# Graph attention: the scoring of the coming block one place later in each block's turn

**Profiler page.** One profiled execution on the slowest core, in us unless ns is written; L12 is line 12 of the kernel. 1 busy time (PEld: TensorE's weight loads), 2 busy tenths in 40 slices (PEclk: granted clock), 3 DMA queues, 4 the chain that ended last, 5 costly groups with the idle time before them and its releaser, 6 DMA issues. The chain is left out here.

```text
span 3873.5 us, 62556 instructions
## 1 busy us (share of the span) xinstructions
PE 2909.5 (75%) x11557; PEld 1920.9 (50%) x11603; DVE 2986.0 (77%) x6089; ACT 2099.4 (54%) x4716; POOL 2135.7 (55%) x2219
## 2 busy tenths in 40 slices
PE   4788865555577777777764777774389999999798
PEld 3677743333345555556543445442135555555556
DVE  8999855555465999999886788787669999999545
ACT  2799933333323556656314667662227777777321
POOL 2777757777756666666405777771015555555100
PEclk9999977777788999999886887787699999999899
DMA  4003023333424666666514445453236666666501
GB/s 144 7 13 45 23 81 102 105 102 103 100 64 156 198 193 196 195 191 198 119 45 118 125 128 130 124 131 32 79 114 187 185 185 185 185 187 185 140 0 33
DMA packets 286537, 468.38 MB, mean 121 GB/s; under 512 B 103465, under 2 KB 191887, under 8 KB 286329
## 3 DMA queue, kind: packets, MB, share of 16 engines
q0 software_dynamic: 127360, 355.00, 32.5%
q1 hardware_dynamic: 141637, 88.68, 8.9%
q10 hardware_dynamic: 17470, 23.95, 1.8%
HBM read 425.87 MB, written 41.87 MB: 121 GB/s over the span
## 5 line engine op out<-in xcount | busy, mean ns | idle before, releaser
L2083 POOL DMA_INDIRECT x_nodes<-dst_table,m_idx x440 | 424.7, 965 | 540.0 <-ACT m_idx L2091 243.9
L1321 POOL DMA_INDIRECT l_gathered<-value_key_table,l_idx x448 | 450.0, 1004 | 231.8 <-issue 130.8
L1321 POOL DMA_INDIRECT l_gathered<-xl_table,l_idx x448 | 425.3, 949 | 266.1 <-issue 130.7
L1799 PE MATMUL l_ps_sums<-l_values,l_is_lane 128*128 128x257 f32 x880 | 326.2, 534 | 247.4 <-ACT l_values L1775 247.2
L1187 POOL DMA_INDIRECT l_gathered<-h_table,l_idx x440 | 417.2, 948 | 166.8 <-issue 112.3
L2187 PE MATMUL m_ps_sums<-x_nodes 128*128 128x512 f32 x880 | 451.7, 595 | 6.2 <-ACT x_nodes L2114 3.2
L1460 PE MATMUL l_ps_sums<-l_values,l_is_lane 128*128 128x272 f32 x896 | 343.6, 521 | 126.8 <-DVE sums L1595 60.2
L2174 PE MATMUL m_ps_hidden<-src_parts,m_lane_is 128*128 x880 | 428.2, 568 | 1.4 <-ACT m_attr_turned L2120 1.4
L554 PE MATMUL ps_place<-place_chunks,place_lanes 128*128 128x440 f32 x1664 | 366.6, 376 | 68.1 <-ACT place_chunks L523 40.3
L1595 DVE TENSOR_TENSOR sums<-sums,l_ps_sums 128x264 f32 (+1 forms) x896 | 376.5, 420 | 48.6 <-PE l_ps_sums L1460 17.9
L1460 PE MATMUL l_ps_sums<-x_nodes 128*128 128x264 f32 x896 | 281.5, 429 | 155.3 <-DVE sums L1595 76.0
(11 more groups left out here) (347 smaller groups left out, 6077.2 us busy)
## 6 DMA issues: line engine op xcount, KB each, us to landing
l_lane_row<-lane_rows_a SPq DMA_DIRECT2D x224, 128.0 KB, 3.6
m_lane_row<-lane_rows SPq DMA_DIRECT2D x88, 160.0 KB, 3.5
l_gathered<-value_key_table,l_idx POOLq DMA_INDIRECT x448, 3.9
l_gathered<-xl_table,l_idx POOLq DMA_INDIRECT x448
l_gathered<-h_table,l_idx POOLq DMA_INDIRECT x440
x_nodes<-dst_table,m_idx POOLq DMA_INDIRECT x440, 3.7
x_table<-x_nodes ACTq DMA_DIRECT2D x2, 3328.0 KB, 12.8
value_key_table<-p_slots SPq DMA_DIRECT2D x26, 256.0 KB, 2.0
```

The source lines that it names most:

```text
L1321: pool.indirect_dma_start(gathered[:, c, j, :], None, table, bass.IndirectOffsetOnAxis(idx[:, c, j:j + 1], 0))\
L1799: nc.tensor.matmul(ps_sums[:, G * u + j, 0:width], is_lane[:, u, j, :], values[:, u, j, :], start=True, stop=True).then_inc(s_sums, 1)
L2083: pool.indirect_dma_start(gathered[:, c, :], None, table, bass.IndirectOffsetOnAxis(idx[:, u, j:j + 1], 0))\
```

**Old kernel.**

- median of three runs: 3884.77 us
- profiled execution, its time: 3875.28 us
- its span in the trace: 3873.5 us
- VectorE busy: 2986.0 us (77%)
- TensorE busy, matmuls: 2909.5 us (75%)
- GpSimd busy: 2135.7 us (55%)
- ScalarE busy: 2099.4 us (54%)
- gathers of layer A: 448, 450.0 us busy, 1004 ns each
- gathers of layer B: 448, 425.3 us busy, 949 ns each
- sums of both layers on VectorE (L1595): 896, 376.5 us busy, 420 ns each

**Computes.**

```python
# layer A (L1)
sim = jnp.einsum('hed,hed->eh', q[:, c, :], k[:, r, :]) * scale     # c: destination, r: source
m = jax.ops.segment_max(sim, c, num_segments=bs)
p = jnp.exp(sim - m[c])
attn = p / jax.ops.segment_sum(p, c, num_segments=bs)[c]
agg = jax.ops.segment_sum(attn.T[..., None] * v[:, r, :] ..., c, num_segments=bs)
# layer B (L2)
logits = jax.nn.leaky_relu(a_src[src] + a_dst[dst], 0.2)
seg_max = jax.ops.segment_max(logits, dst, num_segments=n)
ex = jnp.exp(logits - seg_max[dst])
alpha = ex / jax.ops.segment_sum(ex, dst, num_segments=n)[dst]
out = jax.ops.segment_sum(xl[src] * alpha[:, :, None], dst, num_segments=n) + bias
```

**Patch.** The scoring of `new`'s groups is put later in the turn. On VectorE group 0 goes from the scans at the turn's start to the place that group 1 had, 1 to that of 2, 2 to that of 3, and group 3 follows at once behind it. On TensorE the rows of groups 0 to 3 of `new` go to the places of groups 1 to 3 of `new` and 0 of `after`; on ScalarE the one-hot matrices of groups 2 and 3 go one place later. Every instruction is still there, with the same operands.

```diff
 # ScalarE, period
-                    if new:
-                        turned_lanes(new, 2)
                     if old:
                         lanes(old, 0)
 ...
                         nc.scalar.copy(carries[:, 0, :, :], pass_on[:, :, 0:SB]).then_inc(s_carries, 1)
                     if new:
-                        turned_lanes(new, 3)
+                        turned_lanes(new, 2)
                     if old:
                         lanes(old, 1)
 ...
                         nc.scalar.activation(factor[:, :], carried[:, 2:2 + H], ACT.Exp, scale=scale).then_inc(s_factor, 1)
+                    if new:
+                        turned_lanes(new, 3)
 # TensorE, period
-                    rows = rows_of_query(new, 1) if new else no_rows
 ...
-                    row_of(rows, 0, 1)
                     sums_of(earlier, 2, 0)
-                    row_of(rows, 2)
-                    sums_of(earlier, 2, 1, 2)
-                    row_of(rows, 3)
-                    rows = rows_of_query(new, 2) if new else no_rows
+                    rows = rows_of(0)
+                    row_of(rows, 0)
+                    sums_of(earlier, 2, 1)
+                    row_of(rows, 1)
+                    sums_of(earlier, 2, 2)
+                    row_of(rows, 2, 3)
                     sums_of(earlier, 2, 3)
+                    rows = rows_of(1)
+                    row_of(rows, 0)
                     sums_of(earlier, 3, 0)
-                    row_of(rows, 0)
+                    row_of(rows, 1)
                     sums_of(earlier, 3, 1)
 ...
-                    row_of(rows, 1, 2, 3)
+                    row_of(rows, 2, 3)
                     sums_of(earlier, 3, 2, 3)
-                    rows = rows_of_query(new, 3) if new else no_rows
+                    rows = rows_of(2)
                     row_of(rows, 0, 1)
 ...
                     row_of(rows, 2, 3)
-                    rows = rows_of_query(after, 0) if after else no_rows
                     sums_of(old, 0, 0, 1, 2)
+                    rows = rows_of(3)
                     row_of(rows, 0, 1)
                     sums_of(old, 0, 3)
                     row_of(rows, 2)
 # VectorE, period
-                    sums_of(earlier, 1, 1)
-                    if new:
-                        score_first(new, 0)
-                    sums_of(earlier, 1, 2)
-                    if new:
-                        score_second(new, 0)
-                    sums_of(earlier, 1, 3)
+                    for j in range(1, G):
+                        sums_of(earlier, 1, j)
 ...
                     if new:
-                        score_first(new, 1)
+                        score_first(new, 0)
                     sums_of(earlier, 2, 3)
                     tiles_next(earlier, 3)
                     if new:
-                        score_second(new, 1)
+                        score_second(new, 0)
 ...
                     if new:
-                        score_first(new, 2)
+                        score_first(new, 1)
 ...
                     if new:
-                        score_second(new, 2)
+                        score_second(new, 1)
 ...
                     sums_of(old, 0, 1)
                     if new:
-                        score_first(new, 3)
+                        score_first(new, 2)
                     sums_of(old, 0, 2)
                     if new:
+                        score_second(new, 2)
+                        score_first(new, 3)
                         score_second(new, 3)
```

More of the change, by code:

```diff
@@ L1384, in period @@
                         nc.scalar.activation(factor[:, :], carried[:, 2:2 + H], ACT.Exp, scale=scale).then_inc(s_factor, 1)
+                    if new:
+                        turned_lanes(new, 3)
+                    if old:
                         act.wait_ge(s_less, 2 * s + 2)
@@ L1438, in rows_of_query @@
                     return row
[L1440 to L1443, removed]
                 def sum_up(block, q, *chunks):
@@ L1487, in no_rows, with rows_of @@
                         pass
-                    rows = rows_of_query(new, 1) if new else no_rows
+                    def rows_of(q):
+                        return rows_of_query(new, q) if new else no_rows
                     sums_of(earlier, 1, 3)
@@ L1535, in _ @@
                 pe.wait_ge(s_start, 1)
-                query_rows(Block16(0, 0, 0), 0)
                 periods(pe, period)
```

**After the run.** The kernel needs nearly the same time, 0.24% more.

The kernel became slower: 3893.74 us, median of eight runs (3891.74 to 3897.86), against 3885.0 us before (3881.16 to 3890.9). The ratio is 1.0024, with a 95% interval of 1.0013 to 1.0035.

What follows compares the result with a forecast made beforehand. It took VectorE to set layer A's pace and GpSimd's gathers to limit layer B. Gains of 35 and 17 us sum to 52 us: 3884.77 - 52 = 3833 us, range 3812 to 3860.

Steps and rivals of the forecast that it cites:

- The waits for gathered rows should nearly all go: Layer A, before VectorE scores a group: scoring one place later removes nearly all of 43.5 us of waits.
- Layer B gains 17 us: Layer B: at most about 31 of 64.1 us of waits return before GpSimd limits; less new delay, gain about 17 us.
- The delay of the last rows: Layer B, turn's end: VectorE needs the last row matmul at once; estimated a microsecond of new delay.
- About 8 us for new small gaps: Layer A, VectorE: group 3's two steps directly adjoining and less work between first scans take about 8 off 43.5 us.
- The strongest other side: Bunched scores at turn's end delay next first scan, say 2.7 us in 56 turns: about 3928 us; slower by over 0.2%: 0.06.

**Why the prediction was wrong.**

It forecast 3833 us, a gain of 52 us in the two attention layers; the kernel became 8.7 us slower.

**Main cause of the outcome.** In the layer that scores by dot products, the change leaves TensorE idle for 3.13 us at the end of each turn, and its granted clock falls to 1.2 GHz just as the next turn's sums begin. These sums are what VectorE, which sets the pace, now waits for, as the scores that stood between them are gone. Where one kernel had turns with and without the low clock side by side, VectorE waited 2.4 and 0.8 us for sums, and the turns took 26.1 and 24.5 us. With TensorE kept busy by matmuls of no use (and one sum done earlier, which alone moved the layer by 1.1 us) every turn ran at 2.4 GHz, the layer's gathers spanned 674.1 us and not 703.4 us, and the kernel took 3862.41 us, 0.51% less than before the change, where the change as it is costs 0.24%. So 29.3 of the layer's 35.5 us of loss went when the clock was held; what the moved sum brings at the full clock is in this and was not measured by itself. After the change turns of 24.9 and 26.3 us alternate, all with a low stretch, and with the clock held they take 24.5 us. The Trainium skill, page "TensorE: Matmul & The Clock Gate", section "A second HAM failure mode: psum-queue depth-cycling", tells of another kernel in which TensorE pauses often and briefly between groups of matmuls as it cycles through its PSUM banks, so that the clock swings between its two levels and throughput falls. The traces here agree on the swing and on its price, but the idle time is a single stretch of 3.13 us and another of 2.33 us in each turn, not many short ones.

**"The waits for gathered rows should nearly all go": right in one layer, half right in the other.** They fell from 43.5 to 5.2 us in the dot product layer. In the other they fell from 64.1 to 41.9 us, which is what the prediction said of it: GpSimd becomes the limit.

**"Layer B gains 17 us": right in sign and mechanism, somewhat low.** From first to last gather the layer took 561.4 us, before 586.0 us: 24.6 us won, with GpSimd's waits for a free slot down from 30.9 to 7.0 us. The delay of the last rows that was charged with about a microsecond a turn did not show in the waits for them: four in 400 us, 4.3 us in all, where before the change it was five and 4.0 us.

**"About 8 us for new small gaps" in layer A: this step failed.** The sum took the waits that go and allowed 8 us for what takes their place. The scores that left the turn's start had been covering TensorE: between three additions to the sums stood a score of 1.2 us each, in which TensorE made the next sums. An addition behind which another instruction stands holds VectorE for 0.32 to 0.34 us; with the next addition to the same sums directly behind it that is 0.61 to 0.64 us. This came in no turn before the change and twice in each turn after it. Only 0.21 us of this shows as waiting, for neighbouring instructions overlap by some 0.08 us, and a gap takes that too. And additions now wait for TensorE: 34 times in 500 us with only the two scores of the turn's start moved, 4 times before. With this part of the change alone, in the kernel before, 30.4 us of waits for gathered rows went and the layer got shorter by 1.9 us (667.9 to 666.0 us). With the whole change and the clock held, 38.3 us of these waits are gone and the layer is 6.2 us longer than before. So the term was 28.5 us for the one part and 44.5 us for the whole, not 8. With the 29.3 us of the clock on top, and the 38.3 us of waits that went, this is the layer's 35.5 us of loss.

**TensorE's clock in layer A: left out of the sum, and it was 29.3 us, one moved sum included.** The prediction looked at VectorE, gathers and layer B's rows, and never at TensorE's idle time in layer A or at the clock that follows from it. It put moving TensorE's work in this layer at nothing, without a reason. Before the change the clock fell as well, in many turns, but about 4 us behind the subtraction of the largest score, while VectorE weighed: turns with such a stretch took 23.6 to 24.2 us in most cases, and those without 23.7 to 24.5 us. After it the fall comes 11.5 to 12.6 us behind the subtraction, at sums with no scores between them. The place in the turn is not enough by itself: with twenty matmuls of no use added to each turn of the kernel before, the clock fell 10.3 to 11.4 us behind the subtraction in twelve turns, and with the scores still between the sums these took 23.5 to 24.3 us.

**The strongest other side** was named as scores bunched at the turn's end that hold up the next turn's first scan. The kernel did end slower, but not by that way: the first scan waited for 2.4 us in 500 us of layer A after the change, and for 0.9 us before.

**What fell on the way.** One idea was that the PSUM bank held longer is itself the cost: freed earlier, it changed the layer by 1.1 us. Another was that the order of TensorE's rows and sums is the main cost: in the kernel before, with the two scores of the turn's start already moved, late rows cost 4.1 us. At a held clock that order is worth 10.6 us of layer A (674.1 to 663.5 us), and with it the layer is 4.4 us shorter than before the change.

**What stays open.** The clock was held by three fillings at once, with one sum done earlier; which of the three is enough was not tried. Nor was the clock held in the kernel before: twenty added matmuls of no use in each turn left it at 0.95 of full, so that a low clock costs little there is read from the turns of two traces, and what a held clock would bring there is not known. The end of the change alone (groups 2 and 3 later, the turn's start as before) was not tried either. And each layer's time comes from one profile of each kernel.

**What to carry to other kernels.**

A wait that a change removes is worth no more than the distance to the next limit: before work is moved away from between an engine's dependent steps, add up what the other engine does in that time, since the moved work may be its cover. When a move makes TensorE idle for some microseconds, look in the windows of the trace for where in the turn the granted clock falls, and what the engine that sets the pace is doing then. Here the same low clock was harmless where VectorE had scores between its additions, and cost up to 1.8 us a turn of 24.5 us where it had none. An order of work should be judged at both clocks: one edit of the order cost 10.7 us with the clock falling and brought 10.6 us with it held.

**What the runs showed of the hardware that was not expected.**

Matmuls of no use made the kernel faster: with 68 more of them in each turn of layer A (and one sum moved), the kernel went from 3893.74 to 3862.41 us. A filling of less than half that size was hardly worth anything by itself: with 28 more in each turn layer A went from 703.4 to 700.0 us, since the clock still fell in nearly every turn. Even with 28 and the sum moved, when TensorE's longest idle stretch was 2.33 us, it fell in every third turn.

Turns settled into patterns in step with the clock: 26.3 and 24.9 us in turn after the change, and 24.5, 24.5 and 26.1 us over and over with 28 matmuls and the early sum. A mean over the layer hides that these are different turns.
